# Paired expert tiles of 128 rows, biases carried as a weight row, and part of the gathers written plainly

**Trace summary.** The page is one execution under the profiler, slowest core; times in us unless marked ns, Lnnn a source line. Parts: engine busy times, 40 slices in busy tenths (PEclk is TensorE's granted clock), DMA queues, the critical chain, the costliest instruction groups (busy, mean ns, idle before and its releaser), DMA issues.

```text
span 888.0 us, 19486 instructions
## 1 busy us (share of the span) xinstructions
PE 704.0 (79%) x4422; PEld 596.0 (67%) x4422; DVE 672.8 (76%) x1859; ACT 471.6 (53%) x1340; POOL 659.1 (74%) x516
## 2 busy tenths in 40 slices
PE   0425463005999999789999997999999999999996
PEld 0314342004888888678888886788888888888885
DVE  5789999002898887669888875788888888888884
ACT  2658786204899998879899898111112121111110
POOL 0277777777777776788888888888888888888860
PEclk9999999999999999989999999899999999999997
DMA  9722365824777877679898988333334433334330
GB/s 255 290 96 105 119 218 211 299 92 144 230 244 242 245 238 231 196 175 214 201 214 201 206 202 185 37 52 60 62 64 80 69 59 62 61 60 62 62 53 24
DMA packets 132227, 131.49 MB, mean 148 GB/s; under 512 B 16736, under 2 KB 121568, under 8 KB 132064
## 3 DMA queue, kind: packets, MB, share of 16 engines
q1 hardware_dynamic: 83040, 93.33, 35.2%
q0 software_dynamic: 49152, 37.78, 22.2%
HBM read 64.66 MB, written 66.39 MB: 148 GB/s over the span
## 4 chain that ended last, share of the span: by engine, by line
PE 42%; POOL 28%; issue 13%; DMA 7%; ACT 5%; SPq 3%; DVE 2%; ACTq 1%; DVEq 0%; POOLq 0%
POOL expert_rows L397 28%; PE bank L747 7%; PE ob L772 6%; PE bank L750 6%; DMA xin<-expert_rows 5%; PE kvb L720 3%; PE bank L736 3%; PE bank L730 2%; PE kvb L802 2%; PE ob L759 2%; PE kvb L674 2%; PE kvb L804 2%; PE bank L713 2%; PE bank L677 1%; PE ob L684 1%
## 5 line engine op out<-in xcount | busy, mean ns | idle before, releaser
L415 POOL DMA_INDIRECT xres<-expert_out,gidx x256 | 404.9, 1582 | 80.3 <-issue 77.5
L397 POOL DMA_INDIRECT expert_rows<-xr,sidx x256 | 254.0, 992 | 119.9 <-issue 81.4
L1064 DVE TENSOR_SCALAR glu<-kvb,wslot 128x256 f32<-128x256 f32 x192 | 92.7, 483 | 118.3 <-PE kvb L674 62.1
L667 PE MATMUL bank<-cst,xin 128*128 128x128 f32 x384 | 78.5, 288 | 68.2 <-DMA xin<-expert_rows 66.9
L522 ACT ACTIVATE yo<-ob,xin 128x128 f32<-128x128 f32 x384 | 125.1, 394 | 5.1 <-PE ob L684 2.8
L674 PE MATMUL kvb<-xT,wslot 128*128 128x256 f32 x384 | 118.2, 390 | 5.4 <-issue 4.8
L684 PEld LDWEIGHTS ob<-wslot,hid 128*128 128x128 f32 x768 | 111.9, 191 | 15.4 <-DVE hid L1077 4.5
L510 ACT ACTIVATE xT<-bank 128x256 f32<-128x256 f32 x192 | 80.0, 416 | 73.5 <-PE bank L667 65.9
L684 PE MATMUL ob<-wslot,hid 128*128 128x128 f32 x768 | 117.4, 276 | 0.5 <-DVE hid L1077 0.5
L677 PE MATMUL bank<-xT,wslot 128*128 128x256 f32 x384 | 115.6, 383 | 0.0
L504 ACT ACTIVATE wslot<-W 128x386 f32 x192 | 107.1, 559 | 1.0 <-ACT W L496 1.0
(11 more groups left out here) (151 smaller groups left out, 1291.7 us busy)
## 6 DMA issues: line engine op xcount, KB each, us to landing
xin<-expert_rows SPq DMA_DIRECT2D x192, 160.0 KB
expert_out<-yo SPq DMA_DIRECT2D x192, 128.0 KB
expert_rows<-zeros SPq DMA_DIRECT2D x66, 160.0 KB, 2.2
W<-weights SPq DMA_DIRECT2D x1, 6176.0 KB, 19.4
spill<-xc SPq DMA_DIRECT2D x16, 320.0 KB, 2.2
expert_rows<-xr,sidx POOLq DMA_INDIRECT x256
xres<-expert_out,gidx POOLq DMA_INDIRECT x256
xc<-spill SPq DMA_DIRECT2D x16, 256.0 KB, 3.1
```

Of the source, the lines that this page charges most:

```text
L397: pool.indirect_dma_start(out=xs[g][:, :], out_offset=bass.IndirectOffsetOnAxis(ap=sidx[:, n:n + 1], axis=0), in_=row(s * TPS + t, 0, ROW) ...
L415: pool.indirect_dma_start(out=xres[:, (s * TPS + t) * E:(s * TPS + t + 1) * E], out_offset=None, in_=yd[g][:, :], in_offset=bass.IndirectO ...
L667: m = pe.transpose(XTB[q % 2][:, i * P:(i + 1) * P], xin[q][:, i * ROW:i * ROW + E], ident)
L1064: TS(glu[u][:], GLB[u][:, 0:FT], wslot[q % BUFS][:, WROW - 2:WROW - 1], LIMIT, ALU.add, ALU.min).then_inc(glu_ready, 1)
```

**Old kernel.**

| what | value |
|---|---|
| time, median of 3 runs | 888.81 us (886.97 to 891.55) |
| the profiled execution's own time, and its span | 890.01 us, 888.0 us |
| busy over the span: PE, DVE, ACT, POOL | 704.0, 672.8, 471.6, 659.1 us |
| 250 to 350 us (first group's tiles), PE and DVE busy | 97.2 and 86.6 of 100 us |
| 420 to 540 us (second group's tiles), PE, DVE and ACT busy | 112.1, 97.6 and 109.2 of 120 us |
| the same stretch, DMA engines busy | 90% |
| 640 to 700 us (attention), PE and DVE busy | 60.0 and 50.7 of 60 us |
| L415, gathers: median, first and last start | 1543 ns, 376.6 and 858.1 us |
| L1077, hid: mean of one | 418 ns |
| first projection of attention in the chain that ended last | 547.65 us |
| one sequence of attention to the next in that chain | 20.0 us |

**Computes.**

```python
xn = layernorm(x)                                   # x is 16 x 512 x 128, float32
x + linear_attention(xn, W_qkv, W_out) + ffn(xn)    # attention: 16 heads of 8, causal

def ffn(x):                                          # 32 experts, 4 chosen per token
    t = rmsnorm(x) * norm_scale
    g = t @ gate_w.T + gate_b
    vals, idx = top_k(g, 4)
    w = softmax(vals)
    combine[token, idx] += w
    h1 = einsum("th,efh->tef", t, w1) + b1
    glu, lin = min(h1[..., ::2], 7), clip(h1[..., 1::2], -7, 7)
    h = glu * sigmoid(1.702 * glu) * (lin + 1)
    out = einsum("tef,ehf->th", h * combine[:, :, None], w2) + combine @ b2
    return x + out
```

**Patch.** An expert's tile is now 128 rows, and each step of the loop handles a pair of them (80 pairs per group, each half with weights of its own). The norm scale and a subtraction of the last feature are multiplied into w1 on TensorE ahead of the tiles; the last feature of each row is set to 1, and b1, sent through DRAM, becomes the last row of w1. Both halves of h1 are clamped by one VectorE instruction, VectorE copies three of four weight sets into their slots, and ScalarE one. All places are worked out before the tiles. In the second group, choices 0 and 1 of each row are gathered without an add, into the space of W, and added to the residual by VectorE. Small buffers of the attention move into the space of the rows.

```diff
+APART = 2
 GSEQ = SEQS // GROUPS
-FT = 256
-SUB = FT // P
...
 BODY = 2 * BUFS
-NT = -(-((CAP * TOPK + NE * (FT - 1)) // FT) // BODY) * BODY
-TILES = GROUPS * NT
-WROW = 2 * FF + E + 2
+NT = -(-((CAP * TOPK + NE * (FT - 1)) // FT) // (2 * BODY)) * BODY
...
+            sp.dma_start(b1s[:], b1).then_inc(b1_loaded, 16)
             sp.wait_ge(fills_ready, 1)
...
-                sp.dma_start(xs[g][NE * SEG:NE * SEG + FT, :].rearrange("(p s) e -> p (s e)", p=P),
-                             zeros[:]).then_inc(dummy_done, 16)
+                sp.dma_start(xs[g][NE * SEG:NE * SEG + FT, :], zeros[:]).then_inc(dummy_done, 16)
+            sp.wait_ge(bias_ready, 1)
+            sp.dma_start(b1_row, b1s[:]).then_inc(b1_kept, 16)
...
                     sp.wait_ge(y_ready, ready(i * BODY + (g * NT + q - BODY)))
-                sp.dma_start(xin[q][:], xs[g][ds(rows[q], FT), :].rearrange("(p s) e -> p (s e)", p=P)
-                             ).then_inc(xs_loaded[q], 16)
+                for h in range(2):
+                    sp.dma_start(xin[q][:, h * ROW:(h + 1) * ROW], xs[g][ds(rows[2 * q + h], FT), :]
+                                 ).then_inc(xs_loaded[q], 16)
 
             def store_rows(g, i, q):
...
+            sp.wait_ge(b1_kept, 16)
+            sp.wait_ge(w1_ready, NE // 2)
+            sp.dma_start(W3[P - 1:P, :, 0:2 * FF], b1_row.unsqueeze(0)).then_inc(b1_in, 16)
...
                         if pair_of or k:
                             pool.wait_ge(added[u], 16 * TPS * (pair_of * TOPK + k))
                         for t in range(TPS):
                             n = (s * TPS + t) * TOPK + k
-                            pool.indirect_dma_start(
-                                out=xres[:, (s * TPS + t) * E:(s * TPS + t + 1) * E], out_offset=None,
-                                in_=yd[g][:, :], in_offset=bass.IndirectOffsetOnAxis(ap=gidx[:, n:n + 1], axis=0),
-                                compute_op=ALU.add,
-                            ).then_inc(added[u], 16)
+                            where = bass.IndirectOffsetOnAxis(ap=gidx[:, n:n + 1], axis=0)
+                            if apart:
+                                pool.indirect_dma_start(
+                                    out=kept(s, k)[:, t * E:(t + 1) * E], out_offset=None, in_=yd[g][:, :],
+                                    in_offset=where).then_inc(added[u], 16)
+                            else:
+                                pool.indirect_dma_start(
+                                    out=xres[:, (s * TPS + t) * E:(s * TPS + t + 1) * E], out_offset=None,
+                                    in_=yd[g][:, :], in_offset=where, compute_op=ALU.add).then_inc(added[u], 16)
...
-                    norm(row_tile(s + 1), s + 1, NBR, RR).then_inc(norm_done, 1)
-                    norm(res_tile(s + 1), s + 1, NB, ONER)
+                    norm(row_tile(s + 1), s + 1, NBR, RR, E - 1).then_inc(norm_done, 1)
...
+                if after:
+                    act.wait_ge(norm_done, s + 2)
+                    norm(res_tile(s + 1), s + 1, NB, ONER)
...
-            norm(row_tile(0), 0, NBR, RR).then_inc(norm_done, 1)
+            norm(row_tile(0), 0, NBR, RR, E - 1).then_inc(norm_done, 1)
+            act.wait_ge(norm_done, 1)
             norm(res_tile(0), 0, NB, ONER)
             route(step, act.Fori, lambda g: None, second_part)
 
 
-            act.wait_ge(w_loaded, 16)
-            act.wait_ge(c_loaded, 48)
-            w1 = W[:].rearrange("p (n c) -> p n c", n=NE)[:, :, 0:2 * FF]
-            act.activation(w1, w1, ACT.Copy, scale=prm[:, P_NS:P_NS + 1]).then_inc(w1_ready, 1)
-            act.wait_ge(w1_ready, 1)
-            act.wait_ge(bias_ready, 1)
+            for k in range(NE // 2):
+                act.wait_ge(w1_done, k + 1)
+                act.activation(W3[:, 2 * k:2 * k + 2, 0:2 * FF], WB[k % 4].rearrange("p (n c) -> p n c", n=2),
+                               ACT.Copy).then_inc(w1_ready, 1)
+            act.wait_ge(b1_in, 16)
             act.wait_ge(tabs_ready, GROUPS)
 
             def weights_in(n, q, e):
 
                 act.wait_ge(y_done, since(n, BUFS - 1))
-                act.activation(wslot[q % BUFS][:], W[:, ds(e * WROW, WROW)], ACT.Copy).then_inc(w_ready, 1)
+                act.activation(wslot[q % BUFS][:, WROW:], W[:, ds(e * WROW, WROW)], ACT.Copy).then_inc(w2nd_ready, 1)
...
-                    m = act.activation(yo[q % BUFS][:, i * E:(i + 1) * E], YB[q % 2][:, i * E:(i + 1) * E], ACT.Copy,
-                                       scale=xin[q][:, ds(e + (i * ROW + E), 1)])
+                for h in range(2):
+                    m = act.activation(yo[q % BUFS][:, h * E:(h + 1) * E], YB[q % 2][:, h * E:(h + 1) * E], ACT.Copy,
+                                       scale=xin[q][:, ds(es[h] + (h * ROW + E), 1)])
                 m.then_inc(y_ready, 1)
...
-                    if not last or q < BODY - AHEAD:
-                        weights_in(n + (q + AHEAD), q + AHEAD, at[q + AHEAD])
+                    if q % 2 and (not last or q < BODY - AHEAD):
+                        weights_in(n + (q + AHEAD), q + AHEAD, at[q + AHEAD][1])
...
+            pe.wait_ge(w_loaded, 16)
+            for k in range(NE // 2):
+                if k >= 4:
+                    pe.wait_ge(w1_ready, k - 3)
+                pe.matmul(WB[k % 4].rearrange("p (n c) -> p n c", n=2), centre[:], W3[:, 2 * k:2 * k + 2, 0:2 * FF],
+                          start=True, stop=True).then_inc(w1_done, 1)
+            pe.wait_ge(w1_ready, NE // 2)
+
...
-            def up(n, q):
+            def up(n, q, second):
                 pe.wait_ge(xT_ready, ready(n))
                 pe.wait_ge(w_ready, n + 1)
-                pe.wait_ge(glu_ready, since(n, 1))
-                pe.matmul(GLB[q % 2][:, 0:FT], wslot[q % BUFS][:, 0:FF], xT[q % BUFS][:],
-                          start=True, stop=True).then_inc(g_done, 1)
-                pe.wait_ge(lin_ready, since(n, 1))
-                pe.matmul(LNB[q % 2][:, 0:FT], wslot[q % BUFS][:, FF:2 * FF], xT[q % BUFS][:],
-                          start=True, stop=True).then_inc(l_done, 1)
+                if q % 2:
+                    pe.wait_ge(w2nd_ready, second)
+                pe.wait_ge(up_ready, since(n, 1))
+                for h in range(2):
+                    for c in range(2):
+                        m = pe.matmul(GLB[q % 2][:, (2 * c + h) * FT:(2 * c + h + 1) * FT],
+                                      wslot[q % BUFS][:, h * WROW + c * FF:h * WROW + (c + 1) * FF],
+                                      xT[q % BUFS][:, h * FT:(h + 1) * FT], start=True, stop=True)
+                m.then_inc(up_done, 1)
...
-                    m = pe.matmul(YB[q % 2][:, i * E:(i + 1) * E], hid[q % 2][:, i * P:(i + 1) * P],
-                                  wslot[q % BUFS][:, 2 * FF:2 * FF + E], start=True, stop=True)
+                for h in range(2):
+                    m = pe.matmul(YB[q % 2][:, h * E:(h + 1) * E], hid[q % 2][:, h * P:(h + 1) * P],
+                                  wslot[q % BUFS][:, h * WROW + 2 * FF:(h + 1) * WROW], start=True, stop=True)
                 m.then_inc(y_done, 1)
...
+            dve.memset(xr[:].rearrange("p (t c) -> p t c", c=ROW)[:, :, E - 1:E], 1.0)
             dve.wait_ge(c_loaded, 48)
             dve.tensor_copy(stri[:], cst[:, C_STRI:C_STRI + P])
+            TS(centre[:], cst[:, C_CENTRE:C_CENTRE + P], prm[:, P_NS:P_NS + 1], None, ALU.mult)
             TS(gatew[:], prm[:, P_GATE:P_GATE + NE], prm[:, P_NS:P_NS + 1], None, ALU.mult).then_inc(consts_ready, 1)
             dve.sem_inc(rank_read, SLOTS)
+            dve.wait_ge(b1_loaded, 16)
+            TS(b1s[:, FF:], b1s[:, FF:], 1.0, None, ALU.add).then_inc(bias_ready, 1)
...
+            def places(part):
+
+                c = part * 3
+                onehot = goh[:, 0:PART, :]
+                cs = slice(part * PART, (part + 1) * PART)
+                off = tf[:, 6 + part * GROUPS // PARTS, :]
+                if part:
+                    dve.wait_ge(place_step, c)
+                TT(onehot, iota_e.unsqueeze(1).broadcast_to([P, PART, NE]),
+                   er[:, 0, cs].unsqueeze(2).broadcast_to([P, PART, NE]), ALU.is_equal).then_inc(place_step, 1)
+                dve.wait_ge(place_step, c + 1)
+                TT(onehot, onehot, off.unsqueeze(1).broadcast_to([P, PART, NE]), ALU.mult).then_inc(place_step, 1)
+                dve.wait_ge(place_step, c + 2)
+                dve.tensor_reduce(gsum[:, cs], onehot, AX.X, ALU.add).then_inc(place_step, 1)
+
+            dve.wait_ge(rank_step, SEQS * 2)
+            for part in range(PARTS):
+                places(part)
+            dve.wait_ge(place_step, 3 * PARTS)
+            TT(er[:, 1, :], er[:, 1, :], gsum[:], ALU.add).then_inc(place_step, 1)
+            dve.wait_ge(place_step, 3 * PARTS + 1)
+            TS(er[:, 0, :], er[:, 1, :], float(NT * FT), float(1 - 2 * NT * FT), ALU.is_ge, ALU.mult
+               ).then_inc(place_step, 1)
```

(146 more changed lines are left out.)

130 lines of the change are left out of this document (62 added, 68 removed).

**After the run.** Change in run time: +1.3%.

The changed kernel takes 900.25 us (898.01 to 902.77, four runs) where the kernel before takes 887.89 us in the same comparison. The ratio is 1.0133, 95% interval 1.0093 to 1.0173, so it is about 12 us slower. The profiled executions lie nearer to each other, with spans of 896.0 and 888.0 us; these 8 us are what the two traces can account for. TensorE's granted clock, averaged over the span, was 0.966 of full speed where it was 0.987; the low stretch lies in the first group's tiles, which run beside the scatters (180 to 280 us: 0.80 against 1.00), and from 400 to 520 us, in the tiles that count here, it was 1.00 in both.

The account below looks back on a forecast made before the run. Three stretches in a row were taken as bounds: GpSimd's scatters, the second group's tiles, TensorE in attention. Sum: 888.8 + 11 (head) - 22 (pairs) + 3 (adds) = 881 us, range 864 to 898.

Parts of the forecast that it names:

- 22 us off for 80 pairs in place of 96 tiles: Second group's tiles: 96 tiles took 166 us, 1.73 each; 80 pairs were to take 144 us, 22 less.
- 1.8 us a pair: Second group's tile loop: each pair was taken at 1.8 us, 144 us in all, against 1.73 us a tile.
- The wait for b1 at the head: Head: VectorE's statistics wait for b1, issued behind x; statistics, first scatter and second group's start 11 us later.
- TensorE's work on a pair is about that of a tile: Tile loop: an up matmul of 256 columns takes 0.43 us, two down matmuls of 128 take 0.44.
- Its copies: Tile loop, VectorE: 1.5 weight copies of 384 columns a pair, 0.9 us at most, perhaps half of that.
- The packets: Tile loop: row loads come as twice the packets, with DMA engines 90% busy; with VectorE's copies might hold a pair at 1.95 us.
- The two adds per sequence on VectorE: Attention: two adds in each of eight sequences take 1.4 us of VectorE's slack; 3 us charged in all.
- VectorE's 3 us of slack per sequence: Attention: VectorE was taken to have 3 us of slack, of which the two adds use 1.4 us.
- Attention did not wait for gathers: Attention: plain gathers expected shorter, but attention did not wait for gathers; TensorE back to back, 20.0 us per sequence.
- The strongest way to slower: VectorE's copies and smaller packets hold a pair at 1.95 us, saving falls to 10 us, adds cost 8: 898 us.

**Why the prediction was wrong.**

The main cause: the forecast took 22 us off for 80 pairs in place of 96 tiles, at 1.8 us a pair. The measured pair takes 2.04 us against 1.71 for a tile, so the second group's tiles give back 1.5 us in all. What holds a pair first is SyncE, which issues three transfers for it where it issued two for a tile: with VectorE's weight copies left out, one row load per pair in place of two took 14 us off the kernel, and a pair from 2.05 to 1.89 us. What remains are the two costs that the change adds, a late start and slower attention (6.9 and 2.6 us in the traces), and the kernel is 1.33% slower, 12 us.

**The wait for b1 at the head: forecast 11 us, right in mechanism and nearly in size.** VectorE's first statistics wait for the load of b1. SyncE issues it behind 4 MB of x, at 12.1 us, and it lands at 18.0 us, while the first quarter of x was there at 9.1 in the kernel before. The first scatter starts 9.1 us later, the last 6.9. With the load issued ahead of x both returned (38.7 and 371.3 us), and the ratio fell by 1.08%, 9.6 us. The load itself cost 9.0 us at the last scatter, and the rest of the change made the scatters 2.1 us shorter. The Trainium skill says on the page "DMA: Bandwidth & Descriptors", section "Queues, rings and completion order", that each DMA engine consumes the descriptors of one queue in ring order; the trace agrees, as these 32 KB landed 5.95 us after their issue began behind x, and 2.3 us after it when they went ahead.

**TensorE's work on a pair is about that of a tile: right.** With one load per pair and without VectorE's copies and the table reads, TensorE was busy 116.5 of 120 us at 1.76 us a pair; before it was 114.0 of 120 at 1.71 us a tile.

**1.8 us a pair: the step that failed.** The sum weighed TensorE, VectorE, ScalarE and the packets, all engines whose busy time the profile prints. It left out what the streams of instructions cost besides: issues of transfers, reads of tables into registers, and the place of an instruction in a chain. Three limits held the pair in turn:
- SyncE issues three transfers a pair, a cycle of 1.72 us, and reads a table of 16 entries once per eight pairs, 1.19 us. It waited 4.1 us in 120, where it had waited 24.9. With one load per pair and the same packets the ratio fell by 1.24%, 11 us, and the second group took 167.5 us in place of 172.7. With VectorE's copies and table gone instead, nothing was gained (1.0156, 2.05 us). With both edits the ratio was 0.9997. So SyncE came first.
- Close behind it stood VectorE: with one load a pair still took 1.99 us. Its copies cost what was forecast, 1.5 of 0.36 us, and its busy time, 88.0 us for 58.7 pairs or 1.50 us each, would have let 1.8 pass. But a copy stands between the clamp and the product that TensorE's second multiplication waits for, and a table read of 1.17 us stops this chain once per eight pairs. With one load, and VectorE's copies and table gone too, a pair took 1.89 us and the second group 159.4 us in the trace; the ratios with and without them, 1.0009 and 0.9997, do not resolve the step.
- Then the table reads of ScalarE and SyncE, 1.67 and 1.19 us once per eight pairs, where the tiles had 1.03 and 0.71. With these gone as well a pair took 1.76 us and the ratio was 0.9825, 15 us below the run that still had them. That run fixed the addresses of the row loads too.

So the 1.8 us forecast is about what a pair costs with one load less, no copies on VectorE and no tables. The packets, which the forecast had named as a way to slower, were not it: with as many and as small as in the change a pair went down to 1.76 us. These loads read the same rows twice, and what that is worth by itself stays open.

**The two adds per sequence on VectorE, for the results gathered plainly: forecast 3 us, right in kind and small in size.** Sequences with two adds take 20.6 us in place of 20.0. With the adds left to the DMA, attention took 339.5 us where it took 343.0 to 344.7, so they cost 3.5 to 5.2 us in the traces, and the ratio fell by 0.67%, 6 us. Against the kernel before attention is 2.6 us longer. So VectorE's 3 us of slack per sequence were not free: from 760 to 820 us TensorE was busy 58.8 us with the adds and 60.0 without.

**Attention did not wait for gathers: right.** With all gathers adding, the last starts at 870.3 us in place of 834.4 and attention is none the longer, 339.5 us. The faster plain gathers (1.07 against 1.58 us) therefore bought nothing, and the adds that pay for them are pure cost.

**The strongest way to slower** had the time nearly right, 898 us, by a pair of 1.95 us and 8 us for the adds. It was right about the cause only in part: it named VectorE's copies, which stand second, and the small packets, with which a pair still came down to 1.76 us, and it missed SyncE. That its sum came near is luck.

The Trainium skill says on the page "VectorE: DVE Perf Modes", section "Mode 2×_2P — use both read ports for one tensor", that an operation with one source reads one tensor through both ports when all is in SBUF. The trace agrees: a copy of 384 columns with one source took 359 ns, while the product of clamped and activated values, with two, took 416 ns for 256.

**What to carry to other kernels.**

Count the instruction streams as engines of their own: transfers issued per tile times their cycle, plus the register reads of tables, stand against the period of the tile even where every printed busy share falls. Here three issues and a share of the table made 2.0 us of a pair's 2.04. Making tiles smaller keeps the arithmetic and multiplies issues and table entries. A new load at the head should be issued before the big ones if anything early waits for it, and work taken off a queue that nobody waits for is worth nothing (the gathers here), while the engine that takes it on may stand in the chain.

**What the runs showed of the hardware that was not expected.**

In the changed kernel the issue of a load takes SyncE 0.33 us, and with the register operations around it 0.43 us, so two loads, a store and the wait instructions between them fill 1.72 us.

Reading a table from SBUF into registers took SyncE 0.30 to 0.31 us for 4 entries in seven of eight reads (0.76 in the first), 0.52 to 0.80 us for 8 entries of the padding, 0.71 us at the median for 8 row entries before and 1.19 us for 16 after. From 8 to 16 entries that is 60 ns for each entry more. SyncE issues nothing in that time: the read that starts at 447.44 us ends at 448.60, and the next load is issued at 448.86. The Trainium skill gives about 600 ns as the floor of a tensor_load on the page "DMA: Bandwidth & Descriptors", section "Latency and other measured facts"; the reads of 4 entries, 300 ns at the shortest, are below it, and the measurement decides.
